# One graph layer on one core: a block's work spread over five groups of tiles

**Profiler page.** The page is one execution under the profiler, slowest core; times in us unless marked ns, Lnnn a source line. Parts: engine busy times, 40 slices in busy tenths (PEclk is TensorE's granted clock), DMA queues, the critical chain, the costliest instruction groups (busy, mean ns, idle before and its releaser), DMA issues.

```text
span 1031.1 us, 15406 instructions
## 1 busy us (share of the span) xinstructions
PE 780.0 (76%) x4350; PEld 612.2 (59%) x4350; DVE 711.5 (69%) x2296; ACT 423.9 (41%) x877; POOL 767.8 (74%) x820
## 2 busy tenths in 40 slices
PE   0487778778778777787777787777877887877787
PEld 0266656656556565566565565665665765656576
DVE  7797988778787665666666756666666667566575
ACT  8983534234334243343342342433433424324323
POOL 7777777777777777777777777777777777777772
PEclk9987886777878878768878778787787678787879
DMA  9693222222222222222222222222222222222221
GB/s 286 178 227 81 57 54 58 55 56 56 55 58 56 54 59 55 55 57 54 57 57 56 56 56 54 59 54 54 59 54 56 58 56 59 54 56 56 55 58 32
DMA packets 51609, 71.44 MB, mean 69 GB/s; under 512 B 13843, under 2 KB 36662, under 8 KB 51526
## 3 DMA queue, kind: packets, MB, share of 16 engines
q0 software_dynamic: 25632, 52.55, 19.6%
q1 hardware_dynamic: 25894, 17.90, 6.7%
HBM read 63.99 MB, written 6.40 MB: 68 GB/s over the span
## 4 chain that ended last, share of the span: by engine, by line
POOL 66%; issue 22%; PE 4%; DVE 2%; DMA 1%; DVEq 0%; POOLq 0%
POOL hg L501 66%; PE acc L1488 2%; DMA hg<-h_table,src_i 1%; PE fin L1615 1%; PE zp L1625 0%; PE acc L1492 0%; DVE blk L1275 0%; DVE blk L1272 0%; PE fin L1522 0%; DVE ring L1030 0%; DVE x_all L1113 0%; PE acc L1495 0%; DVE onehot L1016 0%; PE zp L1511 0%; PE acc L1594 0%
## 5 line engine op out<-in xcount | busy, mean ns | idle before, releaser
L501 POOL DMA_INDIRECT hg<-h_table,src_i x777 | 742.3, 955 | 238.3 <-issue 234.4
L1488 PE MATMUL acc<-onehot,hg 128*128 128x104 f32 (+2 forms) x1602 | 481.4, 404 | 196.3 <-DMA hg<-h_table,src_i 167.8
L1488 PEld LDWEIGHTS acc<-onehot,hg 128*128 128x128 f32 x1602 | 313.5, 244 | 308.6 <-issue 199.4
L1016 DVE TENSOR_SCALAR onehot<-iota,key_f 128x104 f32<-128x104 f32 (+2 forms) x801 | 231.5, 308 | 10.9 <-issue 2.3
L1492 PE MATMUL acc<-onehot,ones_bf 128*128 128x104 bf16 (+2 forms) x801 | 221.4, 276 | 0.0
L1030 DVE TENSOR_TENSOR ring<-ring,acc 128x512 f32 x267 | 181.3, 679 | 50.3 <-PE acc L1495 50.0
L624 ACT ACTIVATE hT<-zp 128x116 f32<-128x116 f32 x50 | 13.4, 267 | 454.0 <-DVE fin L1065 454.0
L1113 DVE SCALAR_TENSOR_TENSOR x_all<-fin,inv,x_all 116x128 f32<-116x128 f32 x400 | 137.5, 344 | 18.4 <-PE fin L1522 17.8
L1522 PE MATMUL fin<-w_sb,blk 128*116 128x128 f32 x800 | 146.1, 329 | 0.0
L614 ACT ACTIVATE loop_far<-iota,loop_key 96x256 f32<-96x256 f32 x267 | 134.1, 502 | 14.7 <-ACT loophot L617 0.7
L617 ACT ACTIVATE loophot<-loop_far,ones 96x256 bf16<-96x256 f32 x267 | 135.6, 508 | 8.7
(11 more groups left out here) (147 smaller groups left out, 376.9 us busy)
## 6 DMA issues: line engine op xcount, KB each, us to landing
hg<-h_table,src_i POOLq DMA_INDIRECT x777, 2.5
out<-x_all SPq DMA_DIRECT2D x53, 58.0 KB
x_all<-in_x SPq DMA_DIRECT2D x7, 384.0 KB, 7.6
h_table<-h_all SPq DMA_DIRECT2D x7, 384.0 KB
h_all<-h_table SPq DMA_DIRECT2D x5, 504.0 KB
x_all<-in_x SPq DMA_DIRECT2D x5, 504.0 KB
w_sb<-in_L_gnn_W SPq DMA_DIRECT2D x1, 512.0 KB
h_all<-h_table SPq DMA_DIRECT2D x1, 448.0 KB
```

Source lines behind the costliest of these rows:

```text
L501: nc.gpsimd.indirect_dma_start(out=hg[:, slot_of(t), :], out_offset=None, in_=x if g < XG else table, in_offset=bass.IndirectOffsetOnAxis( ...
L1016: nc.vector.tensor_scalar(onehot[:, t, 0:(e - a) * R].rearrange("p (r n) -> p r n", r=R), by_node[:, :, a:e], key_f[:, bass.ds(i * IT + t, ...
L1488: nc.tensor.matmul(both[:, 0, :, a:e], hg[:, slot, :], hot.rearrange("p (r n) -> p r n", r=R), start=(j == 0), stop=(j == n - 1), skip_gro ...
```

**Starting point.**

- median of 3 runs: 1031.28 us (1030.39 to 1032.83)
- profiled execution: time 1032.79 us, span 1031.1 us, granted clock of TensorE 0.786
- busy: PE 780.0 us (76%), DVE 711.5 us (69%), GpSimd 767.8 us (74%), ACT 423.9 us (41%)
- chain that ended last: POOL 66%, issue 22%, PE 4%, DVE 2%

**Reference program.**

```python
def _layernorm(x, axis=-1, eps=1e-05):
    m = jnp.mean(x, axis=axis, keepdims=True)
    v = jnp.var(x, axis=axis, keepdims=True)
    return (x - m) / jnp.sqrt(v + eps)

def setup_inputs(seed: int=0):
    ...   # x: 6250 x 128 float32; 106250 edges, sorted by dst, one loop per node among them; types 0..7
    ...   # W: 8 x 128 x 128, W_root: 128 x 128, bias: 128, all float32

def reference(x, src, dst, edge_type_8, L0_gnn_W, L0_gnn_W_root, L0_gnn_bias):
    def _L0_gnn_ref(x, W, W_root, bias, edge_index, edge_type):
        src = edge_index[0]
        dst = edge_index[1]
        n = x.shape[0]
        num_rels = W.shape[0]
        x_j = x[src]
        out = x @ W_root + bias
        for r in range(num_rels):
            m = (edge_type == r).astype(x.dtype)
            msg = x_j @ W[r] * m[:, None]
            agg = jax.ops.segment_sum(msg, dst, num_segments=n)
            cnt = jax.ops.segment_sum(m, dst, num_segments=n)
            out = out + agg / jnp.maximum(cnt, 1.0)[:, None]
        return out
    edge_index = jnp.stack([src, dst])
    h = jnp.maximum(_layernorm(x, axis=-1), 0.0)
    x = x + _L0_gnn_ref(h, L0_gnn_W, L0_gnn_W_root, L0_gnn_bias, edge_index, edge_type_8)
    return x
```

**Change tried.** The two halves of a block get a PSUM bank each and are made in groups 2 and 3 instead of both in group 3; the own rows are copied to SBUF before VectorE uses them; the transposes, the root product, the relations and the terms take other places among the groups.

```diff
--- before.py
+++ after.py
@@ -230,7 +230,7 @@
         fin = pb("fin", [P, 2, 512])
 
         zp = pb("zp", [P, 512])
-        own_part = fin[:, 0, 0:R // 2 * BLK].rearrange("p (r n) -> p r n", r=R // 2)
+        own_part = [fin[:, half, 0:R // 2 * BLK].rearrange("p (r n) -> p r n", r=R // 2) for half in range(2)]
         cntT = zp[0:BLK, P:P + R]
         ownT = zp[:, 256:256 + BLK]
 
@@ -620,7 +620,8 @@
             def own_to_sbuf(b):
                 if not static(b):
                     act.wait_ge(z_root, b)
-                act.wait_ge(own_part_made, 2 * b + 2)
+                    act.wait_ge(own_part_made, 2 * b)
+                act.wait_ge(own_T, b + 1)
                 nc.scalar.activation(hT[:, :], ownT, ACT.Copy).then_inc(own_sb, 1)
 
             def ring_slot(b):
@@ -661,10 +662,11 @@
                     part_wait = PART_GROUPS.index(g + 1) + 1 if isinstance(g, int) and g + 1 in PART_GROUPS else None
                     loop_onehot(g + 1, (q + 1) % GROUPS, part_wait)
                     if b is not None:
+                        if q == 0:
+                            own_to_sbuf(b)
+                        if q == 2:
+                            counts_to_sbuf(b)
                         if q == 3:
-                            own_to_sbuf(b)
-                        if q == 4:
-                            counts_to_sbuf(b)
                             clear(b, slot, 1)
                             clear(b, slot, 0)
                     if part_at(i, q, 3, 2) is not None:
@@ -1052,23 +1054,23 @@
                     fold()
                 dve.sem_inc(summed, 1)
 
-            def make_block(b):
+            def make_half(b, half):
 
                 slot = bass.ds((b % RING) * BLK, BLK)
-                dve.wait_ge(own_T, b + 1)
-                for half, z_done in ((0, z_low), (1, z_high)):
-                    rs = slice(half * (R // 2), (half + 1) * (R // 2))
-                    if half == 0 and not static(b):
+                rs = slice(half * (R // 2), (half + 1) * (R // 2))
+                if half == 0:
+                    dve.wait_ge(own_sb, b + 1)
+                    if not static(b):
                         dve.wait_ge(term_added, terms_before(b - 1) + R // 2 + 1)
-                    if half == 1:
-                        dve.wait_ge(blk_made, 2 * b + 1)
-                    nc.vector.scalar_tensor_tensor(out=own_part, in0=ring[:, 1, rs, slot], scalar=LOOP_FLAG / 2,
-                                                   in1=ownT.unsqueeze(1).to_broadcast([P, R // 2, BLK]),
-                                                   op0=ALU.is_ge, op1=ALU.mult).then_inc(own_part_made, 1)
-                    if not static(b):
-                        dve.wait_ge(z_done, b)
-                    dve.wait_ge(own_part_made, 2 * b + half + 1)
-                    nc.vector.tensor_tensor(blk[:, rs, :], ring[:, 0, rs, slot], own_part, ALU.add).then_inc(blk_made, 1)
+                elif not static(b):
+                    dve.wait_ge(y_ready, b)
+                nc.vector.scalar_tensor_tensor(out=own_part[half], in0=ring[:, 1, rs, slot], scalar=LOOP_FLAG / 2,
+                                               in1=hT[:, :].unsqueeze(1).to_broadcast([P, R // 2, BLK]),
+                                               op0=ALU.is_ge, op1=ALU.mult).then_inc(own_part_made, 1)
+                if not static(b):
+                    dve.wait_ge((z_low, z_high)[half], b)
+                dve.wait_ge(own_part_made, 2 * b + half + 1)
+                nc.vector.tensor_tensor(blk[:, rs, :], ring[:, 0, rs, slot], own_part[half], ALU.add).then_inc(blk_made, 1)
 
             def inverse_counts(b):
                 def without_flag():
@@ -1123,11 +1125,10 @@
                 for q in range(GROUPS):
                     g = i * GROUPS + q
                     between = []
-                    if done is not None:
-                        if q == 1:
-                            between = inverse_counts(done)
-                        if q >= 2:
-                            between = add_terms(done, range((q - 2) * 3, (q - 1) * 3))
+                    if done is not None and q < 4:
+                        between = add_terms(done, range(2 * q + 1, 2 * q + 3))
+                    if b is not None and q == 4:
+                        between = inverse_counts(b) + add_terms(b, range(0, 1))
                     if tiles_in(i, q):
                         onehots(i, q, tiles_in(i, q), between)
                     for step in between:
@@ -1149,8 +1150,8 @@
                         add_group(g - 2, (q - 2) % GROUPS, at[q], 2 * (done + 1) if q == 2 and done is not None else None)
                     if q == 1 and b is not None:
                         finish_sums(b, min(i * GROUPS, GALL) if isinstance(i, int) else i * GROUPS)
-                    if q == 3 and b is not None:
-                        make_block(b)
+                    if q in (2, 3) and b is not None:
+                        make_half(b, q - 2)
                     if part_at(i, q, 0, 0) is not None:
                         run_ends(part_at(i, q, 0, 0))
                     if part_at(i, q, 0, 2) is not None:
@@ -1314,13 +1315,13 @@
             def end():
                 b0, b1, b2, b3 = TAILB
                 at, at_last = places_of(ENDI), places_of(ITERS - 1, 0, GALL + 2 - (ITERS - 1) * GROUPS)
-                onehots(ENDI, 0, GT, inverse_counts(b0 - 1))
+                onehots(ENDI, 0, GT, add_terms(b0 - 1, range(1, 3)))
                 add_group(EARLY - 2, 3, at[0])
-                onehots(ENDI, 1, GT, add_terms(b0 - 1, range(0, 3)))
+                onehots(ENDI, 1, GT, add_terms(b0 - 1, range(3, 5)))
                 add_group(EARLY - 1, 4, at[1])
                 finish_sums(b0, EARLY)
                 finish_sums(b1, EARLY)
-                in_turn(add_terms(b0 - 1, range(3, ADDS)))
+                in_turn(add_terms(b0 - 1, range(5, ADDS)))
                 make_last_block(b0)
                 add_group(EARLY, 0, at[2], 2 * b0)
                 onehots(ENDI, 2, GT, [])
@@ -1513,10 +1514,10 @@
 
             def relations(b, r0, r1, done):
 
-                if r0 == 0 and done is None:
+                if r0 == 0:
+                    pe.wait_ge(blk_made, 2 * b + 1)
+                if r0 == R // 2:
                     pe.wait_ge(blk_made, 2 * b + 2)
-                if not static(b) and r0 == R // 2:
-                    pe.wait_ge(y_ready, b)
                 for r in range(r0, r1):
                     at = (r % (R // 2)) * F
                     last = nc.tensor.matmul(fin[0:BLK, r // (R // 2), at:at + F], blk[:, r, :], w_sb[:, r, :],
@@ -1553,17 +1554,19 @@
                         pe.wait_ge(at_ready, 1)
                         pe.wait_ge(consts_in, 48)
                     if q == 0 and done is not None:
-                        relations(done, R // 2 - 1, R // 2, z_low)
-                        root_of(done)
+                        relations(done, R // 2, R - 2, None)
                     if q == 1 and done is not None:
-                        relations(done, R // 2, R, z_high)
+                        relations(done, R - 2, R, z_high)
                     if b is not None:
+                        if q == 0:
+                            own_transpose(b)
                         if q == 2:
-                            own_transpose(b)
+                            count_transposes(b)
                         if q == 3:
-                            count_transposes(b)
+                            root_of(b)
+                            relations(b, 0, 2, None)
                         if q == 4:
-                            relations(b, 0, R // 2 - 1, None)
+                            relations(b, 2, R // 2, z_low)
                     if static(i, STATICS - 2) and q == 1:
                         tail_transposes()
                     if static(i, STATICS - 1) and q == 1:
@@ -1628,8 +1631,6 @@
 
             def end():
                 b0, b1, b2, b3 = TAILB
-                relations(b0 - 1, R // 2 - 1, R // 2, z_low)
-                root_of(b0 - 1)
                 relations(b0 - 1, R // 2, R, z_high)
                 sums_of(ENDI, 0, GT)
                 tail_counts(0, b0, 2)
```

**Effect.** New time over old: 1.004, so close to no change.

The changed kernel takes 1036.1 us (median of 12 runs, 1035.16 to 1038.53); the kernel before, timed beside it, 1032.26 us. The ratio is 1.004, with a 95% interval of 1.0028 to 1.0052: slower by about 4 us, where about 1.3 us less was forecast.

A forecast was written before the change was run, and what follows sets the result against it. The gathers of L501 were taken to bound the loop, so only the end could move: 1031.3 - 1.3 (0.9 us TensorE, 0.4 us VectorE) = 1030.0 us, between 1028.5 and 1031.9 us 8 times in 10.

The forecast's parts named there:

- The gathers bound the loop: In the whole loop, 777 gathers of L501 take 742.3 us, 238.3 us between them, almost all "issue", not buffer waits.
- The spread over the groups takes nothing off the loop: Placing halves, root product, relations and terms inside the five groups only fills TensorE's 167.8 us waiting; no gain.
- The end gives back 1.3 us: After the chain leaves the gathers at 982.78 us: about 0.9 us off TensorE and 0.4 us off VectorE.
- The bound of 1.9 us: At the end, last gather's rows there at 1016.7 us, sums start at 1018.62 us: at most 1.9 us off.
- The strongest way to the other side: VectorE reading ring and own rows from SBUF might hold up gathers: about 1034 us; no separate chance given.
- the 0.04 us for each of 100 operations: Gather delay assumed if VectorE's 100 operations of 0.645 us, reading both operands from SBUF, held gathers up: about 1034 us.

The follow-up runs named there:

- the three other runs of the new order: The changed kernel with own rows from PSUM (1026.65 us), with the product in SBUF too (1047.04 us), with each own part in two operations (1041.3 us).

**Why the prediction was wrong.**

The main cause: VectorE now reads both operands of the own-part operation, the ring and the own rows, from SBUF, and a gather of GpSimd that starts while this operation runs is held until it ends. GpSimd's gathers, one every 1.25 us, set the pace of the whole loop, so what they lose the kernel loses. 53 of the 777 gathers were held by it for 10.6 us in all. With the own rows read from PSUM again and the rest of the change left in, none was held and the kernel took 1026.65 us, 0.9935 of the time of the kernel before, where the whole change takes 1.004 of it. With a second operand in SBUF also for the addition that follows, that addition, which had held none, held 47 gathers, and the kernel took 1047.04 us, 1.0125 of the time before. The prediction had named this way, and put it aside on the strength of one row; that is the step that failed.

It made two errors, and they partly cancel. The operand's place costs about 11 us, for which the forecast set nothing; the new order brings about 7 us, for which it set 1.3 us. That the miss, 3.8 us slower for 1.3 us faster, is no larger is luck.

Point by point:

- *The gathers bound the loop, 0.94 us and a gap of 0.30 us each.* Right, in every run: the idle time between the 777 gathers stayed at 236 to 239 us, and what moved was their duration. The chain of the profile after gives GpSimd only 37% of the span, against 66% before, because 37 gathers now end their wait on a buffer that TensorE frees. But these waits are 0.31 us each in the mean, as long as the gap that stands there anyway.
- *The spread over the groups takes nothing off the loop.* Wrong by about 6 us. The argument took a gather's duration as fixed, but its mean was 955 ns where the median is 944 ns: 8.8 us of held time were in the kernel before already, 5.6 us of it by one-hot operations of VectorE. In the new order with the own rows in PSUM only 2.6 us are left, the way from the first to the last start is 972.3 us instead of 978.4 us, and the kernel is 0.65% faster than before. That VectorE's work stands differently against the gathers is read from the traces; which of the moves did it wasn't tried.
- *The end gives back 1.3 us, because the count transposes and some of VectorE's terms leave the last stretch.* In part right: in the chain of the kernel after the count transposes are gone and VectorE's terms begin 6.5 us after the rows of the last gather in the chain have landed, where it was 8.0 us; the root product, though, still stands in that stretch. From the start of the last gather to the end of the span, 17.8 us became 16.5 us, which is the size forecast. But with the same end this stretch took 17.4, 17.1 and 15.4 us in the three other runs of the new order, and with the old end and the own rows from SBUF 17.3 us, so that the size came out is not shown to be more than luck. The bound of 1.9 us on it was too low: the 2.47 us to landing run from the start of a gather and not from its end, so the last rows are there at 1015.8 us, 2.8 us ahead of the sums. Nothing hung on it.
- *The strongest way to the other side: two operands from SBUF hold up the gathers, about 1034 us.* This is what happened, and it was put aside for one row: the fold of the ring with itself, 0.74 us at 519.74 us, beside which a gather took 0.94 us. This is the step that failed. That gather started 22 ns after the fold, earlier than nearly all that were held, and the fold itself was the longer one, 0.74 us for 0.69 us. In the same trace two gathers started 77 and 111 ns after two other folds, and took 1.43 and 1.39 us:

```profile
708.32 0.69 DVE L1040 TENSOR_TENSOR ring<-ring 128x512 f32<-128x512 f32 x1
708.43 1.39 POOL L501 DMA_INDIRECT hg<-h_table,src_i  x1 [0.30 <-issue]
...
995.18 0.69 DVE L1040 TENSOR_TENSOR ring<-ring 128x512 f32<-128x512 f32 x1
995.26 1.43 POOL L501 DMA_INDIRECT hg<-h_table,src_i  x1 [0.30 <-issue]
```

A gather that overlaps an operation settles nothing; one that starts well inside it does, and there were two to look at. In the size, the 0.04 us for each of 100 operations became 0.20 us for each of 53 gathers.

The Trainium skill, page "SBUF — State Buffer", section "Who interferes with whom", says that a VectorE instruction with two inputs in SBUF contends with a GpSimd instruction that reads SBUF, and that the second of the two to start waits until the first is done. The traces agree: the gather reads its indices from SBUF, 53 of 53 were held and then ended 0.81 us after VectorE's operation, and with one input in PSUM 0 of 67. The same section infers that a tensor_tensor of two SBUF inputs doesn't stall the making of DMA descriptors. Here it held 47 of 47 indirect gathers; for these the measurement decides.

**What to carry to other kernels.**

Where GpSimd's gathers set the pace, look at their durations, and not only at the waits between them: the sum over the usual duration is time lost to VectorE, and the rows name the operation, the one that ended a fixed time before the long gather did. There, try to keep one of the two operands of a long VectorE operation in PSUM; here four more waits were the price, and the kernel took 0.9935 of the time before, against 1.004 with both in SBUF. One overlap without loss refutes nothing; take all pairs in which the later one starts inside the earlier.

**What the runs showed of the hardware.**

- A gather (0.944 us) that starts 50 to 500 ns after a VectorE operation of two SBUF operands (0.645 us) ends 0.81 us after that operation's end, in each of the 53 cases of the changed kernel. One that starts up to 37 ns ahead of it isn't held (0.94 us); at 22 ns after the start it went both ways, 0.94 us beside a fold in the kernel before and 1.43 us beside an own part in the old order with the own rows from SBUF.
- Two own-part operations of 0.40 us, issued one behind the other with no wait between them, overlap by 0.09 us and hold a gather as one of 0.71 us would: it ends 0.81 us after the second, in each of 57 cases.
- One-hot operations of one SBUF operand and a scalar, 0.27 to 0.32 us each, also held gathers: 66 of them for 5.6 us in the kernel before, 0.09 us each in the mean. It goes either way there. Of the 56 gathers that start 50 to 80 ns after a one-hot of 184 columns, 27 took 1.05 to 1.07 us, beside one-hots of 0.30 to 0.32 us, and 29 took 0.94 or 0.95 us, beside one-hots of 0.34 to 0.35 us: either the gather or the one-hot is the longer. What decides isn't shown.
- Whether a gather is held is a matter of phase, and the phase roughly repeats from iteration to iteration: in the kernel before, for half of the 50 blocks the gather nearest to the first own-part operation starts 167 to 248 ns after it. In the old order, with the copy to SBUF ahead of VectorE's operation, 13 gathers started 50 to 500 ns after it instead of 67.
